# One load for the first stage's projection, output matrices permuted by small loads, new orders, in an eight-core decoder of four layers

### What is the reference?

```python
# _L0_xcond_ref: attention within a window around p_t
score = einsum('nqh,hk,nlk->nql', decoder_h_t, W_a, encoder_outputs)
score = where(mask, -1e9, score)
align = softmax(score) * gauss
context = einsum('nql,nlh->nqh', align, encoder_outputs)
return tanh(concatenate([context, decoder_h_t], axis=2) @ W_c.T)
# _L1/_L2/_L3_xcond_ref: attention with 16 heads of 8
scores = einsum('bhqd,bhkd->bhqk', q, k) * tau + delta
x = einsum('bhqk,bhkd->bhqd', softmax(scores / sqrt(8)), v)
return x.transpose(0, 2, 1, 3).reshape(B, L, 128) @ Wo.T + bo
# layers
x = x + _L0_xcond_ref(ctx, _layernorm(x), _lenS2, condB_pt, ...)
x = x + _L0_ffn_ref(_layernorm(x), ...)   # 8 experts of 512, gelu, best 2; then a layer norm
x = x + _L1_xcond_ref(_layernorm(x), ctx, ctx, ...)
x = x + _L1_ffn_ref(_layernorm(x), ...)   # 16 experts of 64 and a shared one, silu
x = x + _L2_xcond_ref(_layernorm(x), ctx, ctx, ...)
x = x + _L2_ffn_ref(_layernorm(x), ...)   # 8 experts of 512, relu
x = x + _L3_xcond_ref(_layernorm(x), ctx, ctx, ...)
x = x + _L3_ffn_ref(_layernorm(x), ...)   # 8 experts of 512, gelu
```

### Which lines change?

- `wcT` is no longer loaded by ScalarE's queue as its third transfer; it comes in one transfer with `waT`, the second on SyncE's queue, behind x. What waited for `wc_in` waits for `wa_in`.
- The small inputs (`small`) and the second piece of the experts are issued ahead of the two transfers of `keyrows`, which stood before them.
- The rows of Wo are permuted by the loads: four transfers of 32 rows for each head layer go straight to `wo`. The matmul with `turn`, VectorE's copy and GpSimd's making of `turn` are gone; `project` waits for the loads.
- Landing times and some costs in `steps()` are new, and the whole table `URGENCY` is another one (152 lines for 154), so the orders on all engines differ. Its lines are cut below.

```diff
@@ -81,9 +81,9 @@
         return key
 
     arrive = {}
-    for name, at in (("start", 0.9), ("x", 3.5), ("ctx", 4.4), ("wa", 4.4), ("places", 4.6), ("wc", 5.4), ("lens", 4.6), ("heads0", 7.6), ("moe0_0", 9.1), ("keyrows", 9.8), ("moe0_1", 11.2),
-                     ("small", 11.9), ("b2", 12.1), ("moe0_2", 15.2), ("moe0_3", 18.4), ("moe0_4", 21.8), ("wq0", 24.0), ("heads1", 25.9), ("heads2", 28.3), ("gated", 36.3), ("wq1", 36.5),
-                     ("wq2", 39.2), ("moeB", 51.0)):
+    for name, at in (("start", 0.9), ("x", 3.75), ("ctx", 4.5), ("wa", 4.9), ("places", 4.8), ("wc", 6.0), ("lens", 4.8), ("heads0", 9.3), ("moe0_0", 11.0), ("small", 11.8), ("moe0_1", 13.2),
+                     ("keyrows", 14.0), ("b2", 14.2), ("moe0_2", 16.8), ("moe0_3", 19.8), ("moe0_4", 23.0), ("wq0", 25.2), ("heads1", 26.7), ("heads2", 28.7), ("gated", 36.3),
+                     ("wq1", 36.5), ("wq2", 39.2), ("moeB", 51.0)):
         arrive[name] = add("dma " + name, "arrive", name, cost=at)
 
 
@@ -101,14 +101,14 @@
         apply_ = add("vector", "window_apply", g, cost=0.27, after=[stats], rank=r)
         front = add("tensor", "window_front", g, cost=0.15, after=[apply_, arrive["ctx"]], rank=r)
         fc = add("scalar", "window_front", g, cost=0.18, after=[front], rank=r)
-        sc = add("tensor", "window_scores", g, cost=0.33, after=[fc, wac], rank=r)
+        sc = add("tensor", "window_scores", g, cost=0.36, after=[fc, wac], rank=r)
         mix = add("tensor", "window_mix_x", g, cost=0.25, after=[fc, arrive["wc"]], rank=r + 1)
-        mask = add("vector", "window_mask", g, cost=0.85, after=[tables], rank=r)
-        gauss = add("scalar", "window_gauss", g, cost=0.45, after=[arrive["places"]], rank=r)
+        mask = add("vector", "window_mask", g, cost=0.93, after=[tables], rank=r)
+        gauss = add("scalar", "window_gauss", g, cost=0.64, after=[arrive["places"]], rank=r)
         sg = add("vector", "window_gauss", g, cost=0.26, after=[gauss, root], rank=r)
-        sm = add("vector", "window_shift", g, cost=0.58, after=[sc, mask, root], rank=r)
+        sm = add("vector", "window_shift", g, cost=0.6, after=[sc, mask, root], rank=r)
         ex = add("scalar", "window_exp", g, cost=0.45, after=[sm], rank=r)
-        al = add("vector", "window_align", g, cost=0.45, after=[ex, sg], rank=r)
+        al = add("vector", "window_align", g, cost=0.5, after=[ex, sg], rank=r)
         at = add("tensor", "window_align", g, cost=0.15, after=[al], rank=r)
         turned[g] = add("scalar", "window_align", g, cost=0.18, after=[at], rank=r)
         mx = add("tensor", "window_mix", g, cost=0.23, after=[turned[g], wvc, mix], rank=r)
@@ -120,7 +120,6 @@
     add("scalar", "gelu_table", cost=0.15, after=exps, rank=3)
 
     add("pool", "zero_values", cost=2.74, after=[arrive["start"]], rank=0)
-    turned_rows = add("pool", "turn_rows", cost=0.3, after=[arrive["ctx"]], rank=5)
     blocks = add("vector", "key_blocks", cost=0.55, after=[arrive["ctx"]], rank=9)
     tau = add("pool", "tau_of_rows", cost=0.85, after=[arrive["keyrows"], blocks], rank=5)
     kb, qb, k_pair, q_pair = {}, {}, {}, {}
@@ -137,11 +136,11 @@
 
     def keys_and_values(w, last, free):
         last = add("tensor", "keys", w, cost=0.845, after=[k_pair[w], arrive["ctx"], last], rank=3)
-        read = [add("scalar", "keys", w, a, cost=0.7, after=[last, kb[w]], rank=4) for a in range(NB)]
+        read = [add("scalar", "keys", w, a, cost=0.8, after=[last, kb[w]], rank=4) for a in range(NB)]
         k_read[w] = read[-1]
         k_done[w] = [add("pool", "keys", w, j, cost=0.65, after=[read[j // 2], arrive["keyrows"]], rank=4) for j in range(NJ)][-1]
-        last = add("tensor", "values", w, cost=0.66, after=[turned_rows, free, wvc, arrive[f"heads{w}"], arrive["ctx"], last], rank=4)
-        v_done[w] = add("vector", "values", w, cost=0.73, after=[last], rank=5)
+        last = add("tensor", "values", w, cost=0.44, after=[free, wvc, arrive[f"heads{w}"], arrive["ctx"], last], rank=4)
+        v_done[w] = add("vector", "values", w, cost=0.46, after=[last], rank=5)
 
     keys_and_values(0, wac, None)
     chain["k"], chain["exp"] = k_read[0], None
@@ -260,152 +259,154 @@
 
 
 URGENCY = {
-    ('pool', 'experts_root', 0, 1): 25, ('pool', 'experts_root', 1, 0): 3, ('pool', 'experts_root', 1, 1): 27, ('pool', 'experts_root', 2, 0): 15,
-    ('pool', 'experts_root', 2, 1): 14, ('pool', 'experts_root', 3, 0): 29, ('pool', 'experts_root', 3, 1): 2, ('pool', 'halves'): 28,
...
@@ -554,7 +555,6 @@
         m_pad = sb("m_pad", [P, P])
         probs = sb("probs", [KEYS, H * P])
         rden = sb("rden", [P, P])
-        turn = sb("turn", [P, P])
         wo = [sb(f"wo{w}", [P, P]) for w in range(HEAD_LAYERS)]
         attnT = sb("attnT", [P, P])
 
@@ -598,14 +598,13 @@
         def ps_keys(a):
             return psS[:, 2 + a, 0:GK]
 
-        ps_wo = psS[:, 1, G * P:(G + 1) * P]
 
         def ps_values(g):
             return psS[0:KEYS, 1, g * P:(g + 1) * P]
 
-        names = """x_in ctx_in wa_in places_in wc_in lens_in keyrows_in heads_in0 heads_in1 heads_in2 wq_in0 wq_in1 wq_in2 small_in b2_in gated_in
+        names = """x_in ctx_in wa_in places_in  lens_in keyrows_in heads_in0 heads_in1 heads_in2 wq_in0 wq_in1 wq_in2 wo_in0 wo_in1 wo_in2 small_in b2_in gated_in
             moe0_in0 moe0_in1 moe0_in2 moe0_in3 moe0_in4 moeB_in moe3_in out_done
-            half_ready vaug_zeroed zeroed b2_zeroed comb_zeroed ones_ready vec_step turn_ready tau_step blocks_ready k_bias_ready q_bias_ready
+            half_ready vaug_zeroed zeroed b2_zeroed comb_zeroed ones_ready vec_step tau_step blocks_ready k_bias_ready q_bias_ready
             window_var heads_var experts_var post_var eps_ready
             window_rstd heads_rstd experts_rstd post_rstd
             wa_ps wa_ready gauss_arg gauss_ready gauss_scaled xw_ready xwT_ps xwT_ready window_ps window_shifted window_exp
@@ -684,7 +683,7 @@
         @block.sync
         def _(sp):
             sp.dma_start(x[:, :], t["x"]).then_inc(s["x_in"], 16)
-            load(sp, first, "first", FIRST["waT"].start, FIRST["waT"].stop, "wa_in")
+            load(sp, first, "first", FIRST["waT"].start, FIRST["wcT"].stop, "wa_in")
             sp.dma_start(lens_i[:, :], t["lens"]).then_inc(s["lens_in"], 16)
             load(sp, heads[0], "heads0", HEADS["wk"].start, HEADS_N, "heads_in0")
             expert = MOE_N // E8
@@ -693,21 +692,29 @@
                 load(sp, moeA, "moe0", MOE0_FROM[n] * expert, MOE0_FROM[n + 1] * expert, f"moe0_in{n}")
 
             experts_in(0)
+            sp.dma_start(small[:, :], t["small"]).then_inc(s["small_in"], 16)
+            experts_in(1)
             load(sp, keyrows, "keyrows", TAU_AT, KEYROWS_N, "keyrows_in")
             load(sp, keyrows, "keyrows", 0, GK, "keyrows_in")
-            experts_in(1)
-            sp.dma_start(small[:, :], t["small"]).then_inc(s["small_in"], 16)
             sp.wait_ge(s["b2_zeroed"], 2)
             sp.dma_start(b2_0[0:E8, :], t["b2_0"]).then_inc(s["b2_in"], 16)
             sp.dma_start(b2_2[0:E8, :], t["b2_2"]).then_inc(s["b2_in"], 16)
             for n in range(2, len(MOE0_FROM) - 1):
                 experts_in(n)
             load(sp, heads[0], "heads0", HEADS["wq"].start, HEADS["wq"].stop, "wq_in0")
+
+            def wo_in(w):
+                rows_of = t[f"heads{w}"][:, HEADS["woT"]].rearrange("(r j d) c -> j r d c", j=NJ, d=HD)
+                for j in range(NJ):
+                    sp.dma_start(wo[w][ROW * j:ROW * (j + 1), :], rows_of[j, :, :, :]).then_inc(s[f"wo_in{w}"], 16)
+
+            wo_in(0)
             for w in range(1, HEAD_LAYERS):
                 load(sp, heads[w], f"heads{w}", HEADS["wk"].start, HEADS_N, f"heads_in{w}")
             sp.dma_start(gated_w[:, :], t["gated"]).then_inc(s["gated_in"], 16)
             for w in range(1, HEAD_LAYERS):
                 load(sp, heads[w], f"heads{w}", HEADS["wq"].start, HEADS["wq"].stop, f"wq_in{w}")
+                wo_in(w)
             sp.dma_start(moeB[:, :], t["moe2"]).then_inc(s["moeB_in"], 16)
             sp.wait_ge(s["y_ps"], MOE0_TURNS)
             sp.dma_start(moeA[:, :], t["moe3"]).then_inc(s["moe3_in"], 16)
@@ -796,12 +803,6 @@
                 for w in range(HEAD_LAYERS):
                     pool.memset(vaug[w][:, :, :, :], 0.0).then_inc(s["vaug_zeroed"], 1)
 
-            def turn_rows():
-
-                pool.wait_ge(s["ctx_in"], 16)
-                pool.tensor_copy(turn[:, :].rearrange("p (j r d) -> p j r d", r=4, j=NJ),
-                                 ident.rearrange("p (r j d) -> p j r d", r=4, j=NJ)).then_inc(s["turn_ready"], 1)
-
             def tau_of_rows():
 
                 fixed = special[:, :]
@@ -838,7 +839,7 @@
                 pool.tensor_tensor(q_bias[w][:, :, :], over(q_pair[:, :], G), bcast(tau_rows[:, :], NB), ALU.mult).then_inc(s["q_bias_ready"], 1)
 
```

(92 more changed lines are left out.)

203 lines of the change are left out of this document (68 added, 135 removed).

### What does the profiler show before the change?

How to read it: one execution, slowest core, us unless ns; L and a number is a source line. 1 busy time by engine, 2 the same in 40 slices (tenths; PEclk the granted TensorE clock), 3 DMA queues, 4 the chain that set the end, 5 groups by cost and what they waited for, 6 DMA issues and landing times.

```text
span 172.2 us, 4856 instructions; the slowest of 8 cores (170.5 to 172.2 us)
## 1 busy us (share of the span) xinstructions
PE 161.0 (94%) x1850; PEld 150.1 (87%) x1850; DVE 86.4 (50%) x275; ACT 92.4 (54%) x245; POOL 41.7 (24%) x125
## 2 busy tenths in 40 slices
PE   7499999999998889989999999999999799999992
PEld 7398999899987768878899999999999799899992
DVE  3657343347237996677864725437254462542111
ACT  2537786555898454025656564674467427534240
POOL 8302763630004630213075001140012300022000
PEclk9979999999999999999999999999999999999999
DMA  5899999999400996000000000000000000000000
GB/s 118 235 282 338 338 317 360 359 329 343 179 4 0 365 337 280 0 4 0 4 0 4 0 4 0 0 6 0 4 2 4 0 0 4 4 0 15 0 4 15
DMA packets 3654, 18.33 MB, mean 106 GB/s; under 512 B 672, under 2 KB 1840, under 8 KB 2864
## 3 DMA queue, kind: packets, MB, share of 16 engines
q1 hardware_dynamic: 3200, 17.64, 31.3%
q10 hardware_dynamic: 432, 0.38, 1.0%
HBM read 17.89 MB, written 0.13 MB: 105 GB/s over the span
## 4 chain that ended last, share of the span: by engine, by line
PE 76%; ACT 6%; DVE 5%; issue 4%; DMA 4%; POOL 3%; ACTq 1%; DVEq 0%; POOLq 0%
PE psH L1231 27%; PE psY L1231 27%; PE psS L1231 17%; DMA first<-in_first 4%; ACT hT L965 2%; PE psH L1464 2%; PE psM L1231 1%; ACT probs L914 1%; DVE xq L1020 1%; PE psS L1312 1%; ACT L965 1%; DVE m_pad L1111 1%; POOL rstd_heads L756 1%; POOL rstd_experts L756 1%; ACT L914 1%
## 5 line engine op out<-in xcount | busy, mean ns | idle before, releaser
L965 ACT ACTIVATE hT<-psH,small 128x128 f32<-128x128 f32 x128 | 36.5, 372 | 18.3 <-PE psH L1231 15.5
L1231 PE MATMUL psY<-moeA,hT 128*128 128x128 f32 x256 | 35.4, 281 | 1.2 <-DVE x L1173 0.6
L1231 PE MATMUL psH<-xnT,moeA 128*128 128x128 f32 x256 | 34.6, 277 | 0.0
L1231 PEld LDWEIGHTS psY<-moeA,hT 128*128 128x128 f32 x256 | 31.1, 191 | 3.2 <-ACT hT L965 0.9
L1231 PEld LDWEIGHTS psH<-xnT,moeA 128*128 128x128 f32 x256 | 31.4, 192 | 0.6 <-ACT xnT L853 0.2
L1173 DVE SCALAR_TENSOR_TENSOR x<-psY,comb,x 128x128 f32<-128x128 f32 x32 | 11.2, 349 | 27.9 <-PE psY L1231 24.0
L756 POOL TENSOR_TENSOR rstd_experts<-mv_experts,half 128x1 f32<-128x1 f32 x8 | 4.4, 552 | 70.0 <-DVE mv_experts L1014 70.0
L961 ACT ACTIVATE hT<-psH 128x512 f32<-128x512 f32 x16 | 9.6, 597 | 16.5 <-PE psH L1231 15.1
L1231 PE MATMUL psY<-moeB,hT 128*128 128x128 f32 x128 | 18.2, 280 | 0.0
L1231 PE MATMUL psH<-xnT,moeB 128*128 128x128 f32 x128 | 17.8, 276 | 0.0
L1231 PEld LDWEIGHTS psY<-moeB,hT 128*128 128x128 f32 x128 | 15.9, 191 | 0.7 <-issue 0.4
(11 more groups left out here) (176 smaller groups left out, 233.6 us busy)
## 6 DMA issues: line engine op xcount, KB each, us to landing
moeB<-in_moe SPq DMA_DIRECT2D x1, 4096.0 KB, 34.0
moeA<-in_moe SPq DMA_DIRECT2D x1, 4096.0 KB, 16.9
moeA<-in_moe SPq DMA_DIRECT2D x3, 1024.0 KB, 11.9
gated_w<-in_gated SPq DMA_DIRECT2D x1, 1920.0 KB, 21.7
heads<-in_heads SPq DMA_DIRECT2D x3, 516.0 KB, 15.4
moeA<-in_moe SPq DMA_DIRECT2D x2, 512.0 KB, 9.0
heads<-in_heads SPq DMA_DIRECT2D x3, 256.0 KB, 21.8
small<-in_small SPq DMA_DIRECT2D x1, 188.5 KB, 8.8
```

What stands on the lines that cost most here:

```text
L965: last = act.activation(dst[:, cols], bank[:, cols], ACT.Relu if i == 2 else ACT.Gelu, bias=b1)
L1231: return pe.matmul(o, l, r, start=start, stop=stop)
```

### What were the times without the change?

| | |
|---|---|
| time, median of 3 runs | 174.64 us (174.09 to 175.31) |
| the profiled execution's own time | 174.06 us |
| its span on the slowest core (core 5) | 172.2 us |
| spans of cores 0 to 7 | 171.2, 170.5, 171.3, 171.2, 171.1, 172.2, 171.0, 171.4 us |
| mean granted clock of cores 0 to 7 | 1.000, 1.000, 0.998, 0.997, 1.000, 0.988, 0.998, 1.000 |
| TensorE matmuls, busy | 161.0 us (94%), 1850 of them |
| VectorE, ScalarE, GpSimd, busy | 86.4, 92.4, 41.7 us |
| `still` matmuls | x36, 7.7 us |
| transfer of contexts and identity, ScalarE's queue, 184 KB | 3.0 us to landing |
| transfer of `wcT`, ScalarE's queue, 128 KB | 6.4 us to landing |
| transfer of `waT`, SyncE's queue, 64 KB | 2.8 us to landing |

### What was predicted before the run?

The slowest of eight cores sets the time, with TensorE busy 94% of the span: 172.2 us to about 171.4, less 0.45 and 0.26, near 170.7; 1.5 us off 174.64 gives 173.1 us, range 171.1 to 175.4.

### What happened to the run time?

The kernel now needs 0.59% less time.

| | before | after |
|---|---|---|
| time, median of 20 runs | 174.68 us | 173.7 us |
| ratio, 95% interval | | 0.9941 [0.9923, 0.9959] |
| span of the slowest core in the profiled execution | 172.2 us (core 5) | 172.0 us (core 2) |
| TensorE matmuls, busy | 161.0 us | 160.5 us |
| `still` matmuls | x36, 7.7 us | x44, 8.2 us |

What follows compares the result with a forecast made beforehand.

Steps and rivals of the forecast that it cites:

- The gain at the start: Start of the kernel, core 5: gains at most about 1.2 us; slowest core goes from 172.2 us to about 171.4.
- a landing near 5 us: Start: the first projection's matrix, in a 192 KB transfer issued second from 1.17 us, lands at about 5 us.
- The low clock after the wait: Core 5, 8 to 11 us: TensorE at half its clock (0.50) after the late transfer; claimed to go.
- The landing of the weights of experts 2 and 3: Start of expert 2: weights land at 17.80 us on core 0; cores 0, 2, 4 and 7 gain nothing there.
- The Wo matmuls and the copy: Values steps: two of three 0.22 us matmuls after the start save 0.45 us; one VectorE copy on the chain, 0.26.
- The new orders: All engines: some tenths may close or open, counted as nothing; strongest other way, 0.7 us TensorE holes between layers, 176.6 us.
- faster by over 1%: Whole kernel: the outcome of a time lower by over 1%, given a chance of 0.45.

### Why was the prediction right, and which term failed?

**The main cause is the merged transfer.** Alone, with every order as it was, it gave a ratio of 0.9932 [0.9902, 0.9963]; the whole change gave 0.9941 [0.9923, 0.9959]; and the whole change with `wcT` back on ScalarE's queue gave 1.0031 [1.0, 1.0062]. In the kernel before, `wcT` was ScalarE's third transfer and landed after 3.7 to 4.0 us on three cores, after 6.1 to 6.7 us on five. On the late ones TensorE waited 1.0 to 2.0 us. Merged, 192 KB took 3.3 to 4.3 us on all eight, and at most 4.8 in the other traces with it. The Trainium skill, on the page DMA: Bandwidth & Descriptors, section Issuing engines are not separate DMA queues, says that transfers started by different engines run on the same 16 DMA engines and interleave. The trace agrees: on core 5 of before, `wcT` took 6.4 us while the engines moved 273 GB/s between 5 and 8 us, some 820 KB, of which `wcT` is 128 at most. That `wcT` was late because the bytes of SyncE's transfers moved ahead of it was not tried by itself, nor whether the other queue, the earlier place or the single transfer is what helps.

**The gain at the start was put at up to 1.2 us on the slowest core, and at 0.8 in the sum: right in kind, too small in size.** The sum took the slowest core from 172.2 to 171.4 us, where other cores were to hold the time. The median of the slowest core's span over the repeated executions went from 172.95 to 171.8 us, by 1.15, and with the merged transfer alone, against the kernel before in the same session, to the same 171.8. The 1.2 was itself read a little high: TensorE starts expert 2 at 18.88 us on core 5 of before and at 17.84 on core 0, 1.04 apart. The estimate of a landing near 5 us fits: the issue ends at 1.6 us and the landing came 3.3 to 4.3 us later, at 4.9 to 5.9. The forecast took its 172.2 us from one execution, which was lucky: 172.95 is the usual one. At least one core at 172.5 us or more was found in 22 of 30 executions before and in 1 of 19 after.

**The low clock after the wait was forecast to go: right, and it is most of the tail.** The granted clock from 8 to 11 us was 0.50 on the slowest core before, behind a wait of 2.00 us, and 0.58 behind one of 2.40 us where the merge was undone. It is 1.00 on all cores after. Four other cores of before waited 1.0 to 1.65 us at a granted clock of 1.00 and have spans of 170.5 to 171.3 us. The repeated executions show how much hangs on the clock. Of 240 cores before, 77 have a mean granted clock of 0.990 or less; their median span is 172.2 us against 171.1 for the others, and they are 27 of the 38 cores at 172.5 us or more. With the merged transfer alone 1 core of 88 is left with such a clock, with the whole change 1 of 152. With the merge undone it is 19 of 80, and these are all the cores at 172.5 us or more there. The means don't tell where in the kernel the clock was low; in the traces it fell behind a wait in the first 20 us on every core with such a mean.

**The landing of the weights of experts 2 and 3 was said to hold the other cores at 17.8 us: half right.** They were not held there: with the merged transfer alone the median span of all cores fell from 171.4 to 171.0 us, where nothing was counted for them. In the profiled execution expert 2 starts at 17.09 and 16.90 us on cores 4 and 7 after, which had 17.57 and 18.00 before, and their spans fell from 171.1 and 171.4 to 170.0 us. But these weights still limit some cores: in one execution they landed at 19.12 us and gave the slowest core, 172.0 us. Splitting this transfer into two took the long waits away (1.53 us to 0.3) and left the ratio at 0.9938, so they don't set the median time.

**The Wo matmuls and the copy were counted as 0.45 and 0.26 us less: this step failed.** Removed alone, with the orders kept, they shortened nothing: from the moment VectorE adds the first attention to x of sample 0 to the end, the shortest of the eight cores took 159.26 us, and 159.28 before. Ahead of the gated experts TensorE then had to wait for the normalized x, so that 0.04 of the first freed 0.22 us was left when they started. With the new orders the term is real, but smaller than the 0.71 us counted: 159.63 us, and 160.20 with the matmul and the copy put back, so 0.57.

**The new orders were counted as nothing: they cost more than the removed work returns.** With the old orders the shortest time from x of sample 0 to the end is 159.26 to 159.32 us in four kernels, with the new ones and the Wo loads 159.63 to 159.64 in three, so the two together lose some 0.35 us where TensorE waits for no transfer. The loss is at the start, where the path from x of sample 0 to its first expert matmul grows from 2.6 to 3.25 us. The chain of core 1 after shows how (start us, us, what):

```profile
10.86 0.30 DVE x L1073
...
12.04 0.22 DVE vaug L1090
12.26 0.06 issue
12.32 0.49 DVE vaug L1090 x3
12.81 0.26 DVE xa L1020
...
13.90 0.36 PE psM L1230 x2
14.26 1.01 PE psH L1230 x8
```

Before, on the same core:

```profile
11.14 0.30 DVE x L1073
...
12.64 0.03 issue
12.66 0.36 DVE xa L1020
...
13.76 1.17 PE psH L1231 x8
```

VectorE now writes `vaug` ahead of xa, and the router's matmul stands ahead of the experts. The loss shows in the time where the merge was undone: 1.0031, and 173.4 us for the median slowest core against 173.1 of the kernel before beside it. With the merged transfer in place it doesn't show: that transfer alone and the whole change both have 171.8 us. In the trace with the merged transfer alone five of eight cores wait for weights after x, and the median time from x of sample 0 to the end is 160.1 us there, against 160.0 with the whole change. That these waits hide the longer path is an argument from these figures, not a run.

**So the forecast of 1.5 us came near the measured 1.0 in part by luck.** It was made of 0.8 at the start and 0.71 for Wo. The runs show some 1.15 from the merged transfer, in the slowest core's span, and nothing on top of it from the Wo loads and the new orders together. The larger chance, 0.45, was on faster by over 1%; the measured 0.6% lies within 1%, which had 0.40. What remains open is whether the later key rows do anything: the kernel with all transfers and the old orders had 0.9946 [0.9913, 0.998], which overlaps with the merged transfer alone and with the whole change.

### What carries over to other kernels?

This time is that of the slowest of eight cores, and the tail of the transfers at the start ruled it: compare all cores, and more than one execution, before a lone span is taken as the baseline. A small matrix that the first stage needs is worth trying among the first transfers of the queue that feeds it; here, as the last of another queue beside a stream of weights, it cost 0.7%. Work taken from the busiest engine pays only where that engine isn't about to wait for another one: follow the chain behind the freed slot, and make the orders again, before it is counted.

### What did the runs show of the hardware beyond that?

Equal transfers land at very different times, core by core: the same 128 KB took 3.7 to 6.7 us within one execution of the kernel before, 3.5 to 6.3 us with the Wo loads alone, and 4.0 to 7.1 us with the whole change but no merge.

A core's mean granted clock over these kernels comes in two groups, 0.990 or less and 0.996 or more, in every one of the executions counted here. Before, the low group's median span was 1.1 us longer.

A wait early in the kernel costs more than its length. Behind a wait of 1.90 us for weights, sixteen records took 3.57 us where 1.95 is usual, at a granted clock of 0.82 to 0.84 over the ten us around it; that core ended at 172.9 us, the latest of its execution, though its first expert matmul (12.32 us) had been the earliest.

Matmuls in the first us also differ where the rows of the granted clock don't show it: the same four records took 0.66 us on one core and 1.18 on another, both with a granted clock of 1.00. What sets this apart was not tried.
